# Three waits for TensorE in the second group of token row stores

## What was changed

POOL waits at three more places before it issues a store of the second group (`done` counts the stores issued; `TPB * KE` is 12, `B` is 4). Before the third store of the group it waits until TensorE has written the logits of batch 2, before the fifth for the turned heads (`onT`) of batch 3, before the eighth for the output projection (`att`) of batch 3. Nothing else differs.

```diff
@@ place_rows
                     t, k = placements.pop(0)
                     if done < TPB * KE and done % 2 == 0 and 0 <= done // 2 - 1 < len(T_UNITS) - 1:
                         filled(gp, "unit", (T_UNITS[done // 2 - 1], B - 1))
+                    if done == TPB * KE + 2:
+                        filled(gp, "gen", ("lg", B - 2))
+                    if done == TPB * KE + 4:
+                        filled(gp, "gen", ("onT", B - 1))
+                    if done == TPB * KE + 7:
+                        filled(gp, "gen", ("att", B - 1))
                     gp.wait_ge(place_ready, [t0 <= t < t1 for t0, t1 in GROUPS].index(True) + 1)
                     pool.indirect_dma_start(out=slot_dram, ...
```

## The computation

```
x = x + attn(layernorm(x), Wqkv, Wout)                      # 16 heads of 16
x = x + adjacency(ctx, layernorm(x), Wq, Wk, gamma)         # top-k rows of ctx @ ctx.T
h = layernorm(x)
scores = sigmoid(h @ gate_w)                                # 64 experts in 8 groups
topk_ids = top 6 of (scores + bias) in the best 4 groups
buf[expert, slot] = h[token]                                # at most 48 slots an expert
y = segment_sum(w * down(silu(gate(buf)) * up(buf)), token)
out = x + y + shared(h)
```

## The kernel as it stood

| | |
|---|---|
| median of three runs | 329.86 us (327.33 to 330.1) |
| the profiled execution's own time | 332.84 us |
| its span in the profile | 331.1 us |
| busy: TensorE / VectorE / POOL / ScalarE | 230.1 / 202.4 / 142.9 / 97.7 us |
| stores of token rows, line 997 | 48, mean 987 ns, 47.4 us busy |
| share of line 997 in the chain that ended last | 7% |

### Its profile

How to read it: one execution, slowest core, us unless ns; L and a number is a source line. 1 busy time by engine, 2 the same in 40 slices (tenths; PEclk the granted TensorE clock), 3 DMA queues, 4 the chain that set the end, 5 groups by cost and what they waited for, 6 DMA issues and landing times. The chain is left out here.

```text
span 331.1 us, 5164 instructions
## 1 busy us (share of the span) xinstructions
PE 230.1 (70%) x1816; PEld 165.6 (50%) x1816; DVE 202.4 (61%) x646; ACT 97.7 (30%) x156; POOL 142.9 (43%) x185
## 2 busy tenths in 40 slices
PE   6498059369869876977753642293479999985865
PEld 2177057268657665756542431242147776652453
DVE  2127999999999999999642436532015353431355
ACT  1504721143434336357124202200002332332000
POOL 2484670545720220035464727787501455467000
PEclk9769859859999999999596765579598999997699
DMA  6501999059299999002999129930098999910697
GB/s 202 166 0 31 128 126 168 2 71 125 69 142 282 396 385 324 2 0 73 304 331 274 61 79 273 260 72 14 10 186 190 249 263 257 273 42 32 231 419 249
DMA packets 37081, 55.97 MB, mean 169 GB/s; under 512 B 6696, under 2 KB 26931, under 8 KB 37056
## 3 DMA queue, kind: packets, MB, share of 16 engines
q1 hardware_dynamic: 31680, 47.75, 56.1%
q10 hardware_dynamic: 768, 3.54, 5.0%
q0 software_dynamic: 4608, 4.36, 4.4%
HBM read 32.93 MB, written 25.69 MB: 177 GB/s over the span
## 5 line engine op out<-in xcount | busy, mean ns | idle before, releaser
L997 POOL DMA_INDIRECT slot_rows<-rows,arena x48 | 47.4, 987 | 23.6 <-issue 12.4
L1019 POOL DMA_INDIRECT expert_rows<-arena x32 | 31.1, 973 | 37.5 <-ACT arena L868 29.9
L803 ACT ACTIVATE arena<-unit 128x1024 f32<-128x1024 f32 x24 | 24.5, 1023 | 42.9 <-PE unit L492 42.4
L896 POOL TENSOR_SCALAR nmean<-mv 128x2 f32<-128x2 f32 x12 | 2.8, 234 | 75.2 <-DVE mv L1094 68.3
L492 PE MATMUL unit<-arena 128*128 128x256 bf16 (+1 forms) x128 | 30.2, 252 | 0.0
L1056 DVE MAX8 arena<-arena 128x8 f32<-128x256 f32 x80 | 29.8, 411 | 0.2
L1163 DVE TENSOR_REDUCE arena<-unit 128x4 f32<-128x1024 f32 (+1 forms) x24 | 28.9, 1209 | 0.4 <-PE unit L479 0.3
L1061 DVE MATCH_REPLACE8 arena<-arena 128x256 f32<-128x256 f32 x72 | 28.9, 406 | 0.0
L491 PE MATMUL unit<-arena,identb 128*128 128x128 bf16 x128 | 27.0, 228 | 0.0
L478 PE MATMUL unit<-arena 96*128 96x128 bf16 (+1 forms) x96 | 17.6, 268 | 12.2 <-DMA arena<-arena 11.5
L490 PE MATMUL unit<-arena 96*128 96x128 bf16 (+1 forms) x96 | 23.3, 259 | 1.3 <-ACT arena L803 0.9
(11 more groups left out here) (203 smaller groups left out, 557.8 us busy)
## 6 DMA issues: line engine op xcount, KB each, us to landing
ring<-in_w_gu SPq DMA_DIRECT2D x16, 384.0 KB
expert_rows<-blank SPq DMA_DIRECT2D x8, 768.0 KB, 9.2
arena<-in_w_gu SPq DMA_DIRECT2D x16, 384.0 KB, 6.6
arena<-expert_rows SPq DMA_DIRECT2D x7, 768.0 KB, 9.2
slot_rows<-blank SPq DMA_DIRECT2D x1, 4608.0 KB, 18.5
arena<-slot_rows ACTq DMA_DIRECT2D x12, 288.0 KB
arena<-ring_dn SPq DMA_DIRECT2D x24, 128.0 KB, 6.3
ring_dn<-in_w_dn SPq DMA_DIRECT2D x16, 192.0 KB
```

The source lines that it names most:

```text
L803: act_fn(prob[:, n, :], unit_at((key, b)), ACT.Exp, scale=D ** -0.5).then_inc(unit_free((key, b)), 1)
L997: pool.indirect_dma_start(out=slot_dram, out_offset=bass.IndirectOffsetOnAxis(ap=place[:, t, k:k + 1], axis=0), in_=rows[:, t, :], in_offs ...
L1019: pool.indirect_dma_start(out=z_dram, out_offset=bass.IndirectOffsetOnAxis(ap=rowi[:, p:p + 1], axis=0), in_=yrow[:, p % NY, :], in_offset ...
```

## On the chip

Change in run time: -0.8%.

The changed kernel took 329.09 us (median of 26 runs, 324.39 to 333.91), the kernel before 332.06 us in the same sessions (26 runs, 327.33 to 336.79). The ratio is 0.992, 95% interval 0.9886 to 0.9954: 2.6 us faster, 1.5 to 3.8. Ratios here leave out the slowest of the runs on either side, so they aren't quotients of the medians.

The account below looks back on a forecast made before the run. The prediction took a chain from TensorE to POOL, through the normalisation and the stores after it, to set the end. A cost of 1.0 us less a gain of 1.2 came close to nothing: 329.6 us, range 326.3 to 332.0.

Parts of the forecast that it names:

- What bounds: A chain from TensorE to POOL up to the normalisations: delaying the normalisation delays the end; line 997 holds 7% of the last-ending chain.
- The cost: POOL's queue before the normalisation: two stores still stand there after the projection ends, about 195.5 us; costs about 1.0 us.
- the sum: Normalisation's start after the projection: 195.5 + 0.3 + 0.97 + 0.3 + 0.97 + 0.25 = 198.3, against 197.29.
- The gain: TensorE's logits and turned heads: thinning out the stores could give back some of two holes, about 1.2 us.
- the two late hand-offs: ScalarE starts 1.4 us after the logits' modelled end and 1.8 us after the turned heads'; stores possibly the cause.
- The rival: Holes unrelated to stores; late stores push the normalisation back 1.5 to 2 us: 331.5 us; slower by over 1%: 0.13.

## Looking back

### Why the prediction was right, and which of its terms were wrong

**The main cause.** The change is faster because a stretch of TensorE's work is no longer disturbed by a long run of stores: the logits of batch 2, the turned heads and the output projection of batch 3. From the transposes that open this stretch (line 578) to the end of the projection it takes 10.0 us in place of 15.0. Of these 5.0 us, 1.4 and 1.8 are two late hand-offs from TensorE to ScalarE, and 1.8 is the projection: it ran 1.97 us at a granted clock of 1.00 in place of 3.75 at 0.50, TensorE having stood idle for less of the time before it. Four kernels whose stores pause, one trace each, have a stretch of 9.4 to 10.0 us and a projection of 1.96 or 1.97; the four traces without a pause in time have 15.0 to 15.7 and 3.70 to 3.75. That low clock goes with late hand-offs rests on these eight; it can be low without them, as in the projection of batch 2 in the kernel before, which took 3.75 us behind a hand-off on time. Against that stand 3.45 us: the held stores now stand on POOL in a queue between the end of the projection and the normalisation, which starts 5.27 us after the projection in place of 1.82. The net is 1.6 us in the traces, and inside the 1.5 to 3.8 us that the timed runs give.

**The time: right.** 329.6 us was forecast, within 326.3 to 332.0, most likely within 1%; 329.09 us was measured, ratio 0.992. Part of that is luck: the forecast stood on a base of 329.86 us, and the kernel before took 332.06 over more runs. As a difference, 0.3 us was forecast and 2.6 measured, and the two terms below were both counted too small and offset each other. The unchanged kernel measured against itself came out at 1.006, so the 0.8% is little more than what this program's ratios differ by without a change.

**What bounds: right.** The prediction said that a shift of the normalisation is a shift of the end, since POOL sends its remaining stores without a pause. From the transposes to the end of the last store (237.90 us before, 238.44 after) it took 57.45 us before and 55.75 after, 1.7 us less, as much as the normalisation gained. From the transposes to the end of the program it took 150.6 and 149.9 us in two looks at the kernel before and 148.8 with the change, so in these single traces 1.1 to 1.8 us arrived.

**The cost: mis-sized, 1.0 us forecast, 3.45 measured.** The step that failed was that each of the three waits would hold POOL in turn, so that only two stores would be left when the projection ended at 195.5 us. In the changed kernel only the wait for the logits held POOL (4.91 us). The seven stores behind it went out at 1.28 us apiece, and five of them were still to come or under way when the projection ended. The prediction put TensorE's end where it had been; TensorE ended earlier, and the later waits met semaphores already raised. With the wait for the logits alone, stretch and queue were 9.4 and 5.2 us, about as with all three. A slip in the sum is small beside that: it adds 0.25 us, which in the row is the length of the normalisation's first operation and not a time before it; without it the same steps give 198.0, a cost of 0.75 us.

**The gain: mis-sized, 1.2 us forecast, 5.0 measured.** The prediction named the two late hand-offs (the logits are batch 2's, not the last batch's as it has them), said that the stores might cause them, and counted 1.2 of their 3.2 us. All of both came back. It also said that nothing visible but stores ran in them; VectorE was busy for 1.32 of the 1.85 us of the second, with the routing arithmetic that runs beside the same hand-off, on time, after the change. The clock was not counted at all, although the projection's 3.75 us could have been set beside the 1.97 us of the same eight matmuls at 135.05 us in the trace before. The rival, that the hand-offs have nothing to do with the stores and the end comes at 331.5 us, is out. With no wait but the eighth store's for the projection, seven stores run on without a break, the logits' hand-off is late by 3.7 us, and the normalisation starts 17.8 us after the transposes, against 16.8 before. With all seven stores held until the projection, the stretch is 9.9 us, but the queue 9.0.

**The better place.** With the wait for the turned heads alone, four stores go out ahead of the pause and five after it; the stretch stays at 9.6 us and the queue falls to 3.8, ratio 0.983 (0.9764 to 0.9893). That this beats the three waits is shown in the traces alone, by 1.7 us up to the normalisation and 0.7 to the end: the two kernels were not timed against each other, and their medians are 329.31 and 329.09 us.

**What stays open.** Why stores delay a hand-off isn't shown. It isn't the amount of data: with 64 bytes a row in place of 1536 the logits' hand-off was still 2.9 us late. Nor is it code loading: from 186 to 192 us of the kernel before, the DMA engines carried packets of the stores' queue alone. The Trainium skill ("Perfetto Trace Analysis", section "Summary: the profiler window per engine type") says that TensorE's end in a profile is an estimate, so a late hand-off alone could be a matmul that ended late. But where seven stores ran on until the projection, VectorE started on a group of matmuls (modelled end 182.30 us) only at 183.89, when TensorE had begun the next eight at 182.13 and ended them, as modelled, at 183.13: there the signal was late and not the work. Nor did the program's time follow in each case: with all seven stores held until the projection it was 333.03 us beside 333.17, where the trace had 2.7 us more from the transposes to the end; and with the seven left running the ratio was 0.993 (0.9874 to 0.9986), where stretch and queue together were 1.0 us longer.

### What to carry to other kernels

A wait that holds small DMA issues back can pay even where those issues are needed, if a chain of other engines runs beside them: compare the chain with and without a run of issues beside it (15.0 and 10.0 us here), and count idle time twice, once for itself and once for TensorE's clock. Then place the pause so that as few issues as possible queue up ahead of the next dependent work on the issuing engine: in the traces one wait in the better place left 13.5 us from the transposes to the normalisation, three left 15.2. And where the spans of two profiles hide a shift from before the change, count from an instruction that the change can't reach.

### What the runs showed of the hardware that was not expected

- Late hand-offs did not come whenever a store ran beside a matmul. With the change, the heads (189.29 to 189.95) and the projection (190.67 to 192.64) ran beside the first three stores after the pause, and the hand-offs came within 0.04 us. In this stretch they came 0.7 to 3.7 us late where at least five stores had been issued without a break: in the kernel before during the sixth to ninth store of the run, and with the projection's wait alone from the fifth on. That is no rule: earlier in the kernel before, the heads of batch 2 (158.81 + 1.09 = 159.90) reached ScalarE at 159.93 beside the fifth store of a run.
```profile
158.81 1.09 PE L561 MATMUL gen<-identf,arena 128*128 128x128 f32 x4 [1.92 <-issue]
159.93 0.59 ACT L816 COPY arena<-gen 128x512 f32<-128x512 f32 x1 [1.98 <-issue]
```
- In the kernel before it is TensorE's signals alone that are late, and not in this stretch alone. By the semaphore events in the whole trace, as far as they can be matched to instructions, 37 of 55 TensorE signals that fell due beside an indirect store of POOL, or within 0.4 us behind it, rose over 0.3 us after the modelled end, and 1 of 111 others did; of 441 signals of ScalarE and VectorE none was over 0.02 us late.
- It isn't bandwidth: in the kernel before the DMA engines were busy for 0.07 of the time from 185.9 to 189.2 us and for 0.02 from 189.3 to 196.0.
- POOL's time for a store does not depend on its size: 0.97 us with 1536 bytes a row, and as much with 64. The Trainium skill ("Perfetto Trace Analysis", section "DMA Instruction — SWDGE (GPSIMD)") says that such an instruction ends in the profile when its descriptors are written, not when the data has moved; the narrow stores agree.
